# Attention with a row maximum: where TensorE turns the folded maximum, and where VectorE reads it

**Profile.** One profiled execution on the slowest core, in us unless ns is written; L12 is line 12 of the kernel. 1 busy time (PEld: TensorE's weight loads), 2 busy tenths in 40 slices (PEclk: granted clock), 3 DMA queues, 4 the chain that ended last, 5 costly groups with the idle time before them and its releaser, 6 DMA issues.

```text
span 1093.8 us, 19125 instructions
## 1 busy us (share of the span) xinstructions
PE 1010.0 (92%) x7442; PEld 961.9 (88%) x7442; DVE 728.2 (67%) x1134; ACT 577.9 (53%) x663; POOL 613.5 (56%) x308
## 2 busy tenths in 40 slices
PE   2799999998668999999999999999999999999978
PEld 1688888887668999999999999999999999999978
DVE  3977777776466666666666666666666676666674
ACT  1322222221235676666766666676666666666754
POOL 1220000000005787879788787878878787787850
PEclk8799999999778999999999999999999999999989
DMA  9222221111200000101010010101010010100001
GB/s 287 79 78 78 77 71 63 64 61 39 68 19 1 20 22 29 46 4 49 1 49 21 30 31 19 49 2 49 13 37 30 20 49 1 49 6 25 30 5 34
DMA packets 37662, 46.67 MB, mean 43 GB/s; under 512 B 3923, under 2 KB 29012, under 8 KB 37204
## 3 DMA queue, kind: packets, MB, share of 16 engines
q1 hardware_dynamic: 36128, 44.58, 12.5%
q10 hardware_dynamic: 1460, 1.06, 0.3%
HBM read 28.85 MB, written 16.78 MB: 42 GB/s over the span
## 4 chain that ended last, share of the span: by engine, by line
PE 78%; DVE 8%; issue 5%; ACT 5%; DMA 2%; POOL 1%; ACTq 0%; SPq 0%; POOLq 0%; DVEq 0%
PE ps_s L751 31%; PE ps_e L459 15%; PE ps_o L770 9%; PE ps_o L771 9%; PE ps_o L772 9%; ACT th L813 3%; DVE zfold L889 3%; DMA gw<-in_gate_t 2%; PE ps_v L437 2%; PE ps_k L448 2%; DVE th L884 1%; DVE zmax L876 1%; PE ps_m L792 1%; PE ps_m L802 1%; DVE row_max L881 1%
## 5 line engine op out<-in xcount | busy, mean ns | idle before, releaser
L910 POOL TENSOR_TENSOR ring<-ring,top_z 128x1024 f32<-128x1024 f32 x120 | 289.4, 2412 | 253.9 <-ACT top_z L835 253.9
L916 POOL TENSOR_TENSOR p_lo<-ring,p_hi 128x1024 fp32r<-128x1024 f32 x120 | 288.6, 2405 | 134.2 <-ACT p_hi L827 134.2
L751 PE MATMUL ps_s<-xq_hi,k_hi 128*128 128x256 f32 x1024 | 298.4, 291 | 21.8 <-DVE ring L896 14.4
L770 PE MATMUL ps_o<-vals,p_hi 128*128 128x258 f32 x1024 | 292.2, 285 | 3.9 <-DVE att L847 3.1
L751 PE MATMUL ps_s<-xq_lo,k_hi 128*128 128x256 f32 x1024 | 294.6, 288 | 0.0
L751 PE MATMUL ps_s<-xq_hi,k_lo 128*128 128x256 f32 x1024 | 294.3, 287 | 0.0
L771 PE MATMUL ps_o<-vals,p_hi 128*128 128x256 f32 x1024 | 290.4, 284 | 0.0
L772 PE MATMUL ps_o<-vals,p_lo 128*128 128x258 f32 x1024 | 290.0, 283 | 0.0
L896 DVE SCALAR_TENSOR_TENSOR ring<-ps_s,th 128x1024 f32<-128x1024 f32 x128 | 156.6, 1223 | 160.9 <-ACT ps_s L831 160.9
L751 PEld LDWEIGHTS ps_s<-xq_hi,k_hi 128*128 128x128 f32 x1024 | 201.0, 196 | 23.9 <-issue 20.5
L751 PEld LDWEIGHTS ps_s<-xq_lo,k_hi 128*128 128x128 f32 x1024 | 201.4, 197 | 0.0
(11 more groups left out here) (127 smaller groups left out, 1030.5 us busy)
## 6 DMA issues: line engine op xcount, KB each, us to landing
xn_t_scratch<-st_hi SPq DMA_DIRECT2D x16, 256.0 KB, 2.0
xn_t_scratch<-st_lo SPq DMA_DIRECT2D x16, 256.0 KB, 2.2
silu_gate_scratch<-g_sb SPq DMA_DIRECT2D x16, 256.0 KB, 2.2
xq_hi<-xn_t_scratch SPq DMA_DIRECT2D x16, 256.0 KB, 2.6
xq_lo<-xn_t_scratch SPq DMA_DIRECT2D x16, 256.0 KB, 2.9
x_in<-in_x SPq DMA_DIRECT2D x32, 128.0 KB, 2.0
g_in<-silu_gate_scratch SPq DMA_DIRECT2D x32, 128.0 KB, 2.2
out_y<-x_in SPq DMA_DIRECT2D x32, 128.0 KB, 1.7
```

Of the source, the lines that this page charges most:

```text
L751: mm = nc.tensor.matmul(ps_s[:, buf, kt, :], left, right, start=n == 0, stop=n == 3 * KD - 1)
L770: nc.tensor.matmul(o[:, 0:VW], hi, v[:, 0:VW], start=begin, stop=False, skip_group_check=True)
L910: nc.gpsimd.tensor_tensor(ring[:, d % RING], ring[:, d % RING], top_z[:, d // CPB % 2].broadcast_to([P, KPC, GW]), ALU.subtract).then_inc( ...
L916: nc.gpsimd.tensor_tensor(p_lo[:, e % PBUF], ring[:, e % RING], p_hi[:, e % PBUF].bitcast(F32), ALU.subtract).then_inc(p_lo_done, 1)
```

**Timings so far.**

- median of three runs: 1093.49 us
- the profiled execution: 1095.56 us
- its span in the profile: 1093.8 us
- its mean granted TensorE clock: 0.97
- TensorE busy (matmuls): 1010.0 us, 92% of the span
- VectorE busy: 728.2 us, 67%
- ScalarE busy: 577.9 us, 53%
- GpSimd busy: 613.5 us, 56%
- the chain that ended last, by engine: PE 78%, DVE 8%, issue 5%, ACT 5%
- scores: three groups of 1024 matmuls (L751): 298.4, 294.6 and 294.3 us
- weighing: three groups of 1024 matmuls (L770 to L772): 292.2, 290.4 and 290.0 us

**Task.**

```python
# x: (1, 4096, 256); xn = layernorm(x)
q, k, v = xn @ Wq.T + bq, xn @ Wk.T + bk, xn @ Wv.T + bv
qk = q @ k.T                                             # 4096 x 4096
theta = 0.5 + 0.2 * sigmoid(qk) + 0.15 * tanh(qk) + 0.1 * relu(qk)
s = softmax(theta, axis=-1) @ v @ Wo.T + bo
gates = softmax(xn @ gate_w.T + gate_b)                  # 8 experts, the best 2 are kept
g = silu(sum(top_gates * expert_out[top_idx]))
out = x + s * g
```

**Change tried.** The kernel before computes two of the four key tiles of the scores, transposes the fold of the block before, and computes the other two. Now all four tiles come first, the scores are announced, and then come the transposes. On VectorE the reduction of these transposes to the row maximum moves from behind the running maximum of the step to ahead of it. No operation is added or removed.

```diff
                             after(pe, b_done, s - 1)
-                            score(s, (0, 1))
+                            score(s, range(KPC)).then_inc(scores, 1)
                         if c == 0 and 0 < j <= NB:
                             pe.wait_ge(folded, j)
                             for q in range(GT):
                                 mm = nc.tensor.transpose(ps_m[:, 0, q * P:(q + 1) * P], zfold[:, q * P:(q + 1) * P], ident[:])
                             mm.then_inc(zt_ready, 1)
-                        if s < NS:
-                            score(s, (2, 3)).then_inc(scores, 1)
                         if s >= PV_LAG:
                             weigh(s - PV_LAG)
@@ VectorE
+                        if c == 0 and 0 < j <= NB:
+                            dve.wait_ge(zt_ready, j)
+                            after(dve, wide_done, j - 1)
+                            nc.vector.tensor_reduce(row_max[:], ps_m[:, 0].rearrange("p (q n) -> p q n", q=GT), AX.X, ALU.max
+                                                    ).then_inc(max_done, 1)
                         if s < NS:
                             dve.wait_ge(th_done, s + 1)
                             ...
-                        if c == 0 and 0 < j <= NB:
-                            dve.wait_ge(zt_ready, j)
-                            after(dve, wide_done, j - 1)
-                            nc.vector.tensor_reduce(row_max[:], ps_m[:, 0].rearrange("p (q n) -> p q n", q=GT), AX.X, ALU.max
-                                                    ).then_inc(max_done, 1)
                         if s < NS:
                             nc.vector.scalar_tensor_tensor(th[:, buf], ps_s[:, buf], 0.0, th[:, buf], ALU.max, ALU.add
                                                            ).then_inc(a_done, 1)
```

**Estimate beforehand.** The prediction took TensorE to bound the third stage, waiting twice per query block; removing 15 x (1.07 + 0.28) = 20.2 us from 1093.5 us gave 1073.3 us. It predicted 1073.5 us, between 1071 and 1079.

**After the run.** Run time went down by 2.7%.

The changed kernel takes 1065.09 us (median of four runs, 1063.6 to 1065.15) against 1093.85 us before: 28.8 us less, a ratio of 0.973 (95% interval 0.9713 to 0.9747). The figure for before is now the median of four runs. The forecast was 1073.5 us, with a range of 1071 to 1079 us.

What follows compares the result with a forecast made beforehand.

Steps and rivals of the forecast that it cites:

- both waits: Third stage, TensorE, once per query block: 1.07 us before the first transpose pair and 0.28 us before the second would go.
- the 0.4 us forecast: At the first transpose pair: with all scores ahead, TensorE would arrive some 0.4 us after the fold's end, without waiting.
- 15 x (1.07 + 0.28) = 20.2 us: Saving claimed: idle time before the first and second transpose pairs, in each of fifteen blocks that have a following chunk.
- the first boundary was counted like the others: First query block boundary: taken as one of fifteen equal ones, each saving 1.07 + 0.28 us.
- The rival that did not come: TensorE without pauses: granted clock falls to 0.95 over some 700 us, costing 37 us, about 1110 us; slower 0.04.

**Why the prediction was wrong.**

**What holds.** TensorE bounds the attention stage, and it paused twice per query block: before the transposes of the folded maximum (the first pair), and before the transposes of the row maximum that ScalarE has broadcast (the second pair). At the 14 later block boundaries both pauses are gone, nothing took their place, and the granted clock stayed at 1.00 with TensorE busy without a break. That is the main cause: with the new order at these 14 boundaries alone the kernel took 1067.78 us against 1092.42 us, a gain of 24.6 us, where the whole change gave 28.8. At the first boundary the second pair still waits 1.3 us, where the forecast had both waits go. TensorE reaches the first pair only 0.2 us behind the fold's end, not the 0.4 us forecast. The mechanism was right for the 14 boundaries; two terms of the sum were too small, and the time lies 6 us below the range.

**The step that failed first: "15 x (1.07 + 0.28) = 20.2 us", the price of a pause.** A block is the stretch from one turn of the folded maximum to the next. The forecast took the profile's idle time before the transposes, 1.35 us a block, as all that a pause costs. The block length fell by 1.73 us, from 48.15 to 46.42 us. In a running stream a matmul starts every 0.12 us but is drawn 0.28 us long, and idle time is counted only from the end of the drawn bar, so the first 0.16 us of every pause hide in "busy". Behind a pause the transposes and the first matmul start again 0.05 to 0.06 us later than they do in the stream (0.19 to 0.20 us apart, not 0.14). Read from start to start, the two pauses cost 1.28 and 0.49 us, which is the 1.73 us of the block length to within 0.04. Together they lose 0.38 us a block that the matmuls' idle time does not show.

Three kernels with only part of the change agree. With only VectorE's row maximum moved, the first pair's pause, reported as 1.07 us, costs 1.23 us. With the first pair behind three of the four key tiles, a pause reported as 0.39 us costs 0.57 us. With only TensorE's order changed, the second pair's pause is not reported for the matmuls at all and costs 0.24 us. Over 14 boundaries the missing term is 14 x 0.38 = 5.3 us. What is shown is the price of a pause; what happens inside the array during it, no run shows.

The trace had the right price in another row: the weight loads of the two pairs wait 11.4 and 4.3 us in 9 blocks, 1.75 us a block, which agrees with 1.73. In the three kernels with part of the change these waits are 1.27, 0.59 and 0.27 us a block, where the pauses cost 1.23, 0.57 and 0.24.

The Trainium skill, page TensorE: Matmul & The Clock Gate, section Step-by-step: what each phase is for, says that the emptying of one matmul overlaps the filling of the next, so that a single one costs more than its columns; the traces agree, with 0.28 us for a drawn matmul and 0.12 us from start to start. By the formulas of that page (sections Single matmul latency, stated for bf16, and Back-to-back issue gap, the formula without a weight load between the matmuls) 256 columns at full clock make 0.272 and 0.109 us, an estimate of 0.16 us for the hidden part of a pause; the drawn length less the distance between starts gives the same here. The Trainium skill, page Perfetto Trace Analysis, section Tensor Engine Instruction (MATMUL, LD_WEIGHTS), says that the end of a matmul in a profile is estimated and not observed; the pause with no idle time beside it, which costs 0.24 us a block, is in line with that.

**The step that failed second: the first boundary was counted like the others.** At the first block boundary the weighing of values has not begun, so TensorE has nothing to do between the scores and the second pair. The new order at that boundary alone took the kernel from 1093.01 to 1088.35 us (ratio 0.9957, 0.9942 to 0.9973), 4.7 us where 1.35 was counted; the interval allows 3.0 to 6.3 us. In the traces the way from the end of the fold to the end of the next chunk's scores falls from 9.9 to 5.3 us. Of that 3.0 us are work that no longer stands in the chain. Another 1.5 us go with the granted clock: the 24 score matmuls behind the second pair take 4.38 us at a mean granted clock of 0.61 before (second profile), and 2.88 us at 1.00 now. Before, TensorE stood still for 3.1 us ahead of them, now for 1.3 us. In the 23 us behind the first turn the granted clock was 0.66, 0.85 and 0.84 in the three profiles with the old order at this boundary, and 1.00 in the two with the new order. That the shorter pause keeps the clock up is read from these traces; no run changed the pause and nothing else.

**The sum as it should have been.** 14 x 1.73 + 4.7 = 28.9 us, against 28.8 us measured. The two failed terms make up the miss: 5.3 us for the price of a pause and 4.7 - 1.35 = 3.3 us at the first boundary are 8.6 us, and the time came out 8.4 us below the 1073.5 us forecast. The two kernels that split the change by boundaries gave 24.6 + 4.7 = 29.3 us.

**The two halves.** TensorE's half alone (all four key tiles of the scores ahead of the first pair) made the kernel 1067.91 us (before 1093.01), VectorE's half alone (the row maximum ahead of the running maximum) 1083.14 us. The first removes the first pair's pause and, since the scores are announced earlier, half of the second pair's. The second removes the second pair's pause only. Their gains, 25.1 and 9.9 us, add up to more than 28.8 us: by block length they are 1.49 and 0.50 us against 1.73 together, an overlap of 0.26 us a block or 3.6 us over 14 boundaries. The rest of the overlap lies outside these blocks.

**The rival that did not come.** A slower kernel, with a fall of the clock because TensorE has no pauses left as the strongest way to it, was given 4 in 100; the granted clock is 1.00 in every window of the changed kernel from 345 to 1000 us.

**A trap in comparing two traces.** The first profile of the kernel before had a granted clock of 0.66 between 323 and 346 us, a second profile of the same kernel 0.85. The first boundary looked worth 7.1 us by the first pair of traces, and 4.7 us by the second pair and by the timed run. In both the clock had fallen to half level at about 318 us; it came back at 335.4 us in the first profile and already at 321.2 us in the second, there to fall again behind the 3.1 us pause. The timed runs vary too: of eleven executions of the kernel before, the three with a mean granted clock of 0.970 to 0.972 took 1094.65 to 1096.09 us, the other eight, at 0.975 to 0.978, 1091.27 to 1093.65 us. This is an execution's own variation: around the first boundary, where TensorE stops and goes, one trace is not enough.

**What to carry to other kernels.**

In a stream of matmuls, price a pause from start to start: last matmul ahead of it to the second behind it, less the same distance where nothing waits. The matmuls' idle time leaves out 0.16 to 0.24 us per pause here, which matters once pauses are short and many. Read the weight loads' waits beside it: here they gave the price of a pause to within 0.04 us, also where the matmuls' waits showed none. And count the first round of a software pipeline by itself: there the work that hides a wait has not begun, and the same reordering was worth 4.7 us (3.0 to 6.3) against 1.73 us in a later round.

**What the runs showed of the hardware.**

A pause for which the profile reports no matmul idle time, and 0.27 us of waiting for the weight load, cost 0.24 us a block. TensorE busy without a reported gap for some 650 us left the granted clock at 1.00. Two executions of the same program differed in the granted clock of one stretch of 23 us, 0.66 against 0.85, behind the same kind of wait of TensorE, and by 2.4 us in the length of that block (48.5 against 46.1 us). What decides which of the two an execution gets was not tried.
